# Low halves of the last attention's transposes from a full copy on GpSimd, with new order lists

### What does this kernel compute?

```python
# layer L3: one head over all 256 features
Q = x @ Wq;  K = x @ Wk;  V = x @ Wv
sc = jnp.einsum('bld,bmd->blm', Q, K) / 16
sc = jnp.where(adj == 0, -jnp.inf, sc)
...
w = jax.nn.softmax(sc, axis=-1)
out = jnp.einsum('blm,bmd->bld', w, V)
return layer_norm(x + out @ Wo + bo, gamma, beta)
```

### What does the change do?

For l = 4 the low half of the transposed rows is made by GpSimd as full copy minus high half (`T_rest`). ScalarE's full copy now empties the bank, after the high half; the next stream's full copy waits until GpSimd has read the one buffer. The scores wait on the full copy's semaphore instead of the old one. Two durations in the model change (the load of q0, and that of the load in halves), and all five lists of `ORDER` are new.

```diff
+RESTED = (*FULL, 4)
...
 def taker(op):
-    if name == "T" and l in FULL:
+    if name == "T" and l in RESTED:
         return ("T_full", s, l, i)
...
         hi = op("T_hi", s, l, 0, t, ("load_cols", 0, 0, 0) if l in UNFOLDED else None)
-        full = op("T_full", s, l, 0, t) if l == 4 else None
-        return hi, op("T_lo", s, l, 0, hi, full)
+        if l == 4:
+            return hi, op("T_rest", s, l, 0, op("T_full", s, l, 0, hi, ("T_rest", s - 1, l, 0) if s else None))
+        return hi, op("T_lo", s, l, 0, hi)
...
         def split_up(s, l):
-            return rest_ready.at(("T_rest", s, l, 0)) if l in FULL else emptied(("T", s, l, 0))
+            return rest_ready.at(("T_rest", s, l, 0)) if l in RESTED else emptied(("T", s, l, 0))
...
                 elif name == "T_rest":
                     pool.wait_ge(*hi_taken.at(("T_hi", s, l, 0)))
-                    if (s, l) in DIRECT:
+                    if (s, l) in DIRECT or l == 4:
                         pool.wait_ge(*emptied(("T", s, l, 0)))
-                    nc.gpsimd.tensor_tensor(xT[s][:, 1], full(s), xT[s][:, 0].bitcast(F32), ALU.subtract).then_inc(rest_ready.sem, 1)
+                    nc.gpsimd.tensor_tensor(xT[s][:, 1], xT_full if l == 4 else full(s), xT[s][:, 0].bitcast(F32), ALU.subtract).then_inc(rest_ready.sem, 1)
...
                 elif name == "S1":
                     if l == 4:
-                        pe.wait_ge(*hi_taken.at(("T_full", s, 4, 0)))
+                        pe.wait_ge(*emptied(("T", s, 4, 0)))
...
                     else:
-                        activation(xT_full, halves(u), ACT.Copy).then_inc(hi_taken.sem, 1)
+                        if s:
+                            act.wait_ge(*rest_ready.at(("T_rest", s - 1, l, 0)))
+                        taken_by(u, activation(xT_full, halves(u), ACT.Copy))
...
-                    low(u, ("T_full" if l == 4 else "T_hi", s, l, 0), xT[s][:, 1], xT[s][:, 0].bitcast(F32))
+                    low(u, ("T_hi", s, l, 0), xT[s][:, 1], xT[s][:, 0].bitcast(F32))
```

Of the lists, the starts, and the ends of VectorE's and GpSimd's (a line of "..." stands for the rest):

```diff
 "DVE":
-        "stats.0.0.1 stats.0.0 apply.0.0.1 stats.1.0 apply.0.0 apply.1.0 w_lo_dve.0.0 w_lo_dve.1.0 stats.2.0 apply.2.0 square.0.0 floor.0.0 "
+        "stats.0.0 stats.0.0.1 apply.0.0 stats.1.0 apply.0.0.1 apply.1.0 w_lo_dve.0.0 w_lo_dve.1.0 stats.2.0 floor.0.0 square.0.0 apply.2.0 "
...
-        "T_lo.1.4 p_inv.0.4 apply.2.3 T_lo.3.3a o_add.0.4 mask1.1.4 o_add.3.3 stats.3.3 p_inv.1.4 centre.3.3.1 centre.3.3 T_lo.2.4 stats.0.4 "
-        "rescale.3.3 rescale.3.3.1 centre.0.4.1 o_add.1.4 centre.0.4 mask1.2.4 stats.1.4 T_lo.3.4 centre.1.4 centre.1.4.1 rescale.0.4.1 "
-        "rescale.1.4.1 p_inv.2.4 rescale.1.4 o_add.2.4 mask1.3.4 stats.2.4 p_inv.3.4 centre.2.4.1 centre.2.4 rescale.2.4.1 rescale.0.4 "
-        "o_add.3.4 rescale.2.4 o_add.3.4.1 stats.3.4 stats.3.4.1 centre.3.4 centre.3.4.1 rescale.3.4 rescale.3.4.1",
+        "o_add.0.4 mask1.1.4 stats.0.4 T_lo.3.3a centre.0.4.1 o_add.3.3 p_inv.1.4 stats.3.3 centre.3.3 centre.3.3.1 rescale.3.3 centre.0.4 "
+        "rescale.3.3.1 rescale.0.4 rescale.0.4.1 o_add.1.4 mask1.2.4 stats.1.4 centre.1.4.1 centre.1.4 rescale.1.4.1 p_inv.2.4 rescale.1.4 "
+        "o_add.2.4 mask1.3.4 stats.2.4 p_inv.3.4 centre.2.4 centre.2.4.1 rescale.2.4 rescale.2.4.1 o_add.3.4 o_add.3.4.1 stats.3.4 "
+        "stats.3.4.1 centre.3.4 centre.3.4.1 rescale.3.4 rescale.3.4.1",
...
 "POOL":
-        "affine.0.3 v_low.3.3 add_row.0.4 norm.2.3 add_row.3.3 rstd.1.3 affine.1.3 add_row.1.4 norm.3.3 rstd.2.3 affine.2.3 rstd.3.3 "
-        "add_row.2.4 add_row.3.4 rstd.0.4 rstd.1.4 rstd.2.4 rstd.3.4 rstd.3.4.1",
+        "rstd.1.3 v_low.2.3 T_rest.0.4 affine.1.3 add_row.3.3 v_low.3.3 norm.2.3 add_row.0.4 add_row.1.4 T_rest.1.4 norm.3.3 rstd.2.3 "
+        "affine.2.3 add_row.2.4 T_rest.2.4 rstd.3.3 rstd.0.4 add_row.3.4 T_rest.3.4 rstd.1.4 rstd.2.4 rstd.3.4 rstd.3.4.1",
```

More of the change, by code:

```diff
@@ L108 @@
 MOVED = {"load": 900, "load_adj": 450, "load_cols": 200, "load_rows": 6000, "w_load": 900}
-MOVED_FIRST = {("load", 0): 1000, ("load", 1): 1400, ("load", 2): 1400, ("w_load", JOB["k0"]): 1500, ("w_load", JOB["q0"]): 1500, ("w_load", JOB["w1"]): 1300}
+MOVED_FIRST = {("load", 0): 1000, ("load", 1): 1400, ("load", 2): 1400, ("w_load", JOB["k0"]): 1500, ("w_load", JOB["q0"]): 1700, ("w_load", JOB["w1"]): 1300}
 START, COLD = 730, 12500
@@ L382, in step @@
     if (at, s) in APART and (name, l) in STEP_APART:
-        return (*STEP_APART[name, l], 500 if name == "load" else 0)
+        return (*STEP_APART[name, l], 700 if name == "load" else 0)
     return (*STEP_IN.get((name, l), STEP[name]), moved)
@@ L656, in build @@
         taken = [Signal(sem(f"taken{n}"), order, lambda op, n=n: takers.get(op) == n) for n in range(BANKS)]
-        hi_taken = signal("hi_taken", "T_hi T_full v_hi P_hi h_hi", only=lambda op: op[0] != "T_full" or op[2] == 4)
+        hi_taken = signal("hi_taken", "T_hi T_full v_hi P_hi h_hi", only=lambda op: op[0] != "T_full")
         x_in = {(s, g): signal(f"x_in{s}_{g}", "load", 16, lambda op, s=s, g=g: op[1] == s and op[3] == g) for s in range(STREAMS) for g in graphs(s, "0")}
```

### What does the profiler show before the change?

The page is one execution under the profiler, slowest core; times in us unless marked ns, Lnnn a source line. Parts: engine busy times, 40 slices in busy tenths (PEclk is TensorE's granted clock), DMA queues, the critical chain, the costliest instruction groups (busy, mean ns, idle before and its releaser), DMA issues.

```text
span 225.9 us, 5868 instructions; the slowest of 8 cores (224.2 to 225.9 us)
## 1 busy us (share of the span) xinstructions
PE 213.4 (94%) x2028; PEld 203.0 (90%) x2028; DVE 181.3 (80%) x708; ACT 176.5 (78%) x448; POOL 123.0 (54%) x121
## 2 busy tenths in 40 slices
PE   7599899999999999999999999999999999999980
PEld 7499889899999999999999999999889989899870
DVE  2568999989596455783364599999999999999995
ACT  2488999999999996678799945898799878744630
POOL 2258569696795974754551660151832385665412
PEclk9799999999999999999999999999999999999997
DMA  4689701410200103300000050000000000000005
GB/s 113 192 174 247 207 7 46 129 38 25 75 0 18 56 0 96 94 0 3 0 3 0 1 166 24 3 0 0 3 4 0 4 0 0 4 3 0 0 3 186
DMA packets 10684, 10.87 MB, mean 48 GB/s; under 512 B 800, under 2 KB 10528, under 8 KB 10528
## 3 DMA queue, kind: packets, MB, share of 16 engines
q1 hardware_dynamic: 10656, 10.50, 16.9%
HBM read 9.45 MB, written 1.05 MB: 46 GB/s over the span
## 4 chain that ended last, share of the span: by engine, by line
PE 67%; DVE 22%; issue 4%; DMA 2%; POOL 1%; ACT 1%; DVEq 0%; SPq 0%; POOLq 0%
PE bank L832 33%; PE bank L970 9%; PE bank L911 6%; PE bank L936 5%; DVE bank L1156 3%; DVE stats L1195 3%; PE bank L930 3%; PE bank L1000 2%; DVE x L1266 2%; PE bank L949 2%; DMA x<-in_x 2%; DVE xn L1207 2%; DVE x L1212 2%; PE bank L986 2%; PE bank L882 2%
## 5 line engine op out<-in xcount | busy, mean ns | idle before, releaser
L1156 DVE CUSTOM_DVE_ANT_0 bank<-bank,bias 128x128 f32<-128x128 f32 x152 | 39.0, 321 | 7.3 <-PE bank L986 5.3
L1088 ACT ACTIVATE e<-bank,neg_max 128x128 f32<-128x128 f32 x128 | 36.4, 406 | 0.6 <-DVE neg_max L1156 0.6
L777 POOL TENSOR_TENSOR rstd<-var_eps,minus_half 128x2 f32<-128x2 f32 (+1 forms) x26 | 18.1, 698 | 32.2 <-DVE var_eps L1202 31.9
L832 PE MATMUL bank<-xT,w_w 128*128 128x256 f32 x240 | 35.0, 287 | 0.3 <-ACT xT L1056 0.2
L832 PEld LDWEIGHTS bank<-xT,w_w 128*128 128x128 f32 x240 | 30.5, 188 | 1.1 <-ACT xT L1056 0.9
L832 PE MATMUL bank<-w_o,xT 128*128 128x256 f32 x192 | 28.8, 289 | 0.1
L970 PE MATMUL bank<-w_w,hT 128*128 128x256 f32 x192 | 28.6, 289 | 0.0
L812 POOL TENSOR_TENSOR hT<-h,hT 128x512 fp32r<-128x512 f32 x16 | 20.8, 1307 | 13.0 <-ACT hT L1109 12.9
L802 POOL TENSOR_TENSOR xT<-xn,xT 128x512 fp32r<-128x512 f32 x12 | 15.5, 1294 | 19.5 <-ACT xT L1048 16.3
L832 PE MATMUL bank<-xT,w_q 128*128 128x256 f32 x144 | 25.1, 292 | 0.6 <-DVE p L1152 0.6
L832 PEld LDWEIGHTS bank<-w_o,xT 128*128 128x128 f32 x192 | 24.8, 189 | 0.4 <-issue 0.2
(11 more groups left out here) (95 smaller groups left out, 529.0 us busy)
## 6 DMA issues: line engine op xcount, KB each, us to landing
stage<-in_L_gnn_w SPq DMA_DIRECT2D x8, 256.0 KB, 3.8
rows_all<-in_rows SPq DMA_DIRECT2D x1, 1536.0 KB, 14.1
x<-in_x SPq DMA_DIRECT2D x3, 256.0 KB, 5.8
out<-x SPq DMA_DIRECT2D x3, 256.0 KB, 2.7
adj<-in_adj SPq DMA_DIRECT2D x4, 128.0 KB, 6.9
stage<-in_L_gnn_WcT SPq DMA_DIRECT2D x2, 256.0 KB, 2.8
stage<-in_L_gnn_Wo SPq DMA_DIRECT2D x2, 256.0 KB, 2.9
x<-in_x SPq DMA_DIRECT2D x2, 128.0 KB, 2.9
```

What stands on the lines that cost most here:

```text
L777: nc.gpsimd.tensor_tensor(rstd[s][:, g], var_eps[s][:, g], minus_half[:, g], ALU.pow).then_inc(rstd_ready.sem, 1)
L832: last = mm(dst, *pair, start=n == m == c == 0, stop=n == len(PAIRS) - 1 and c == C - 1, skip_group_check=True)
L1088: last = activation(e[:, item(s, l, i) % E_RING, g, :], by_block(u)[:, g], ACT.Exp, scale=-1.0, bias=neg_max[turn(s, l)][:, b, n:n + 1])
L1156: return V.tensor_tensor_reduce(out=scores, in0=scores, in1=mask, op0=ALU.add, op1=ALU.min, scale=-scale, scalar=least, accum_out=neg)
```

### How long did it take before?

| | |
|---|---|
| time, median of 3 runs | 228.73 us (228.01 to 228.75) |
| profiled execution, its own time | 227.79 us |
| its span (slowest core, core 3) | 225.9 us; the eight cores 224.2 to 225.9 |
| granted clock of TensorE, mean by core | 0.987 to 0.997 |
| TensorE (PE) busy | 213.4 us, 94% |
| VectorE (DVE) busy | 181.3 us, 80% |
| ScalarE (ACT) busy | 176.5 us, 78% |
| GpSimd (POOL) busy | 123.0 us, 54% |
| GpSimd's low half of a transpose, 128x512 (L802) | 12 times, mean 1294 ns |
| ScalarE's full copy, 128x512 (L1070) | 4 times, median 610 ns |
| chain that ended last, by engine | PE 67%, DVE 22%, issue 4%, DMA 2% |

### Did it help?

The edit cost 0.88% of the run time.

The changed kernel takes 230.77 us, the median of 5 runs (229.81 us the lowest), against 228.73 us for the kernel before on the same chip: a ratio of 1.0088 with a 95% interval of 1.0056 to 1.0119, so slower by 0.9%, 2.0 us. The spans of the eight cores are 227.0 to 228.9 us, their median 227.9 us where it was 225.1 us. (One run of 254.33 us, in a slower state of the chip, is left out of the ratio.)

A forecast was written before the change was run, and what follows sets the result against it. It took TensorE as the limit until 205 us, with VectorE sharing the end. Gains of 0.5, 0.4 and 0.5 us less 0.3 us made 1.1 us off 228.7: 227.6 us, between 226.2 and 229.5.

The forecast's parts named there:

- small stalls could appear anywhere: In the part where TensorE is the limit, the new lists might cause small stalls; no size given, only a wider range.
- Start: At the first transposes, half of the four go ahead of the second load's statistics; 0.5 us gained, half of 1.06 us.
- Tail: Among the last additions, which wait for VectorE at 219.29 us, one rescaling of 0.4 us fewer; 0.4 us gained.
- Last stream: Low half made through full copy and GpSimd ends near 213.6 us, products with it now start at 213.33; 0.3 us lost.
- Gaps closed by a freer VectorE: Near the end, VectorE loses four subtractions, 2.7 us, mostly hidden behind TensorE's backlog; 0.5 us gained.
- The way to the other side: Stream 2's low half on GpSimd delays stream 3's reciprocal deviation, TensorE runs dry; about 230.2 us, no chance of its own given.

### Why was the prediction wrong?

The prediction said 227.6 us, a gain of 1.1 us from four terms; measured was 230.77 us, 0.9% slower. Main cause: the new order lists, which touch the whole kernel, make TensorE wait in the first 60 us, and the prediction set those waits at zero. With the old lists for the steps of the first 60 us and the new ones behind, code of the change included, the kernel took 228.19 us, 0.9994 of the time before.

The step that failed. The prediction let the new lists count only where it had read rows, in the first ten microseconds and the tail, and said of the rest that "small stalls could appear anywhere", as a reason for a wider range. The lists had the place in plain sight. GpSimd's new list has `rstd.2.0` ahead of `w_lo_pool.2.0`, where the old one has it behind, so two long passes (`w_lo_pool.2.0 T_rest.1.0`) fall beside `apply.2.0`, stream 2's normalisation. TensorE has stream 2's transposes, which need it, ahead of stream 0's scores in both kernels, but in the new list the value product `v.0.0` no longer stands ahead of them, and eight idle matmuls stand behind them. That pair of VectorE's instructions takes 2.62 to 2.66 us on every core where it took 0.73 or 0.74, TensorE stands idle for 2.11 us on the slowest core, and TensorE's useful work (its matmuls without the idle ones) is 2.2 us behind at 18 us. Two runs mend it from two sides. With the scores put ahead of the transposes, one token moved, the kernel took 229.42 us (ratio 1.0027, where the change has 1.0088); with the lists untouched and GpSimd made to wait until VectorE has normalised stream 2, 229.16 us (1.0020), the pair at 0.74 us again. So about 0.6% to 0.7% of the 0.9% is this one place. The Trainium skill, page "SBUF — State Buffer", section "Who interferes with whom", says that VectorE in a mode that uses two ports and GpSimd exclude each other for a whole instruction, whichever issues first. The trace agrees: an instruction of 0.41 us that starts just behind the start of a GpSimd pass of 1.3 us takes 1.35 us and ends 0.15 us after the pass; in which mode VectorE ran it no run shows.

A second, smaller place is between 36 and 42 us, where TensorE was busy for 5.38 of 6 us and had been for 5.99. With the scores alone moved it was 0.7 us behind at 18 us and 1.4 us at 42 us; with the old lists to 60 us, which also bring the value product back ahead of the scores and leave out the idle matmuls there, it was level at both. So the remaining 0.2 to 0.3%, if it is more than noise (the intervals overlap), is made ahead of 60 us; how it is shared between what is left of the first place and the second one stays open.

The terms of the sum, one by one (times are medians of the eight cores):
- Start, 0.5 us gained: wrong. The first transposes do go 1.0 us earlier (6.48 us for 7.47), but the normalisation of the second graph now stands behind the next load's statistics; it starts at 7.24 us where the last of the two started at 7.01, and stream 0's high half at 8.51 where it was 8.21. The place in the queue was changed for one graph and given to the other.
- Tail, 0.4 us gained by one rescaling less among the last additions: right. From the last stream's first addition to VectorE's last step it was 4.31 us and is 3.97, 0.3 us less.
- Last stream, 0.3 us lost by the longer path through GpSimd: right in kind, small in size. From its high half to the copy of its product it was 2.93 us and is 3.43, 0.5 us more.
- Gaps closed by a freer VectorE, 0.5 us gained: TensorE makes up 1.3 us of useful work between 160 and 200 us and loses 0.9 us again by 215 us. The net shows best with the old lists to 140 us and the new ones behind: 228.87 us, ratio 1.0012 (0.9991 to 1.0032), nothing gained that can be measured.
- The way to the other side, stream 3's reciprocal deviation held up behind stream 2's low half on GpSimd: it didn't happen. The low half ends at 209.69 us and VectorE's statistics, which the reciprocal needs, at 209.72; the 230.2 us that it named is near the measured time by luck.

What the change of code is worth depends on the lists. With the old lists and the four low halves put on GpSimd the kernel took 231.83 us (1.0123); in its trace a low half that waits for ScalarE's full copy holds up the normalisation behind it in GpSimd's list by 2.2 us, and no run takes that wait away. With the new lists and the low halves back on VectorE it took 233.17 us (1.0187), so there the move is worth 1.0%. A sum of what each part does alone, 1.2% and 1.9%, would have been as wrong as the prediction's.

### What carries over to other kernels?

When a change brings new order lists, read them from the first token, not only around the code that changed, and ask of each step that now stands ahead on the limiting engine what it waits for, and what work no longer stands ahead of it to fill that wait. Here nothing behind made up an early wait: TensorE's useful work was 2.2 us behind at 18 us and 2.4 us at 215 us. Look also at the idle matmuls that a model of the durations places: eight of them stood here between the transposes and scores whose inputs were ready. Look out for VectorE's steps that fall beside GpSimd's passes; they are in no list of dependencies, and the profile shows them as a busy engine, not as a waiting one.

### What did the runs show of the hardware?

- VectorE's `TENSOR_SCALAR` of 128x256 elements in f32, from SBUF to SBUF, takes 0.39 to 0.42 us when no long GpSimd pass is under way, and 1.34 to 1.40 us when it starts in the first 0.2 us of a GpSimd `TENSOR_TENSOR` of 128x512: 40 such cases in the changed kernel and the one before, on all cores, and each ends 0.15 us after the pass. Eight that start in the last 0.1 us of a pass take 0.40 us, and so do those that start ahead of a pass, by 0.13 us or more; starts in the middle of a pass don't occur. Back to back GpSimd passes of 1.27 and 1.31 us delay two such instructions once each: 2.63 us for the pair. The small `TENSOR_SCALAR` of 128x2, 0.17 us by itself, takes 0.59 us beside the last stream's low half; all that take over 0.25 us, 107 in the changed kernel and 49 in the one before, end within 0.06 us of the end of a GpSimd instruction. The whole wait is counted as VectorE's busy time, with no idle time and no releaser named. That is most of why its busy time went up though it has less to do: its `TENSOR_SCALAR` instructions of these two sizes are busy for 4.7 us longer in all, median of the cores, where the four low halves took 2.7 us.
- After TensorE had stood idle for 2.11 us, its granted clock was 0.59 in the window from 16 to 18 us on the slowest core, so for most of it the lower of the two levels (1.2 GHz), and the scores took 2.09 us at 0.51. Core 3 did the same after 2.10 us. On the six other cores the scores took 1.17 us at 1.00, on one of them also after 2.10 us of idle time and on four after 1.84 to 1.88 us, so this wait alone doesn't decide it.
